# Attention with DMA transposes of x and of the q and k parts, and fillers whole in every second gap

## The chip, the cores and the metric

The kernel runs on one core of a Trainium2 chip. The metric is the device time of one execution in microseconds (us). Below, PE is TensorE (matrix products), ACT ScalarE, DVE VectorE, POOL GpSimd and SP SyncE, which here only issues DMAs.

## The reference

One layer on x of shape (16, 1024, 256): attention whose q, k, v and output projections are quaternion-linear, q and k normalised per quaternion, then a layer norm; then a mixture of experts with a shared expert, and a layer norm. The change touches the attention alone:

```python
q = quat_norm(quat_linear(x, qW, qb))
k = quat_norm(quat_linear(x, kW, kb))
v = quat_linear(x, vW, vb)
q_, k_, v_ = (t.reshape(B, T, H, Dh) for t in (q, k, v))      # H = 16, Dh = 16
scores = jnp.einsum('bthd,bshd->bhts', q_, k_) * scale
scores = scores + jnp.mean(jnp.sin(J[:T])) * 0.1
attn = jax.nn.softmax(scores, axis=-1)
out = jnp.einsum('bhts,bshd->bthd', attn, v_).reshape(B, T, D)
x = _layernorm(x + quat_linear(out, oW, ob), axis=-1)
```

## The kernel before

The attention works batch by batch (16 batches `b` of 1024 tokens, which are 8 tiles of 128 tokens) and within a batch in four head groups `hg` of four heads; `g = 4*b + hg` counts the 64 groups. The second stage, `feed_forward`, follows the attention and is the same in both kernels.

A group is a chain of 32 steps. In each, PE writes scores of two heads for 128 keys and 512 queries into one of the two banks of `psS` (line 750, two products side by side), ACT takes the exp of the bank into `prob` (line 379), and for each two exps PE makes two times four products with v, "PV", into `psO` (line 762). Scores n+1 may be written when exp n-1 has been read. PE does its instructions in the order in which they are written.

Between the scores stand 16 gaps (slots) per group, one for each two exps. In them PE does the fillers: the preparation of two tiles, a and b, of the next batch, and two parts of the output product of groups before. For a tile of 128 tokens the preparation is:

- SP loads x in pairs of tiles into `x_tile` (`load_x`, line 241), DVE finds a power of two to scale by (`scale_of_x`, lines 429 to 440), POOL splits x into a high and a low f16 part in `x_parts` (`split_x`, lines 295 to 299).
- PE turns the parts (`transposes_x`, line 704, four transposes against an identity matrix into the bank `pr0`), DVE copies the result to `xT` (`take_x`, line 492).
- PE makes q, k and v from it (`project`, line 711, six products each; q and k into bank `pr1`, v into `pr0`).
- DVE reads q and k (`take_qk`, line 497), makes the quaternion norms (lines 510 to 514 and `rsqrt`, lines 60 to 71), normalises (line 523) and writes high and low f16 parts, four blocks of 16 per head, to `parts` (lines 526 to 538). This row of steps is called the q/k chain of a tile below; its last step is `kdup`. v is read by line 505 into `v_all`.
- PE turns the parts of q and of k (`transposes_qk`, line 727, eight transposes each into `pr1` and `pr0`), and DVE copies them to `q_mov` and `k_stat` (lines 542 and 546), from which the scores are made. For batch 0, in the prologue, ACT makes these copies and the one of xT (lines 384 to 391).

DVE also turns `psO` (line 557, two halves), divides (lines 564, 566), turns the quotient to `ot` in groups 0 and 2 (line 569), adds the two output parts of a group to `y` (`add_proj`, line 576), and makes the layer norm of the batch before: `ln_stats` in group 2 (line 582), `ln_rstd` and `ln_out` in group 3 (line 596). POOL stages v for the next group (lines 344 and 346, `v_stat`), and in group 0 adds the output bias to the eight tiles of `y` (line 358), once SP has loaded `y` (line 258). SP stores a finished batch in `store` (line 267).

The order on each engine is written out by hand in `body`; which filler stands in which slot is the table `SLOT`. Batches 1 to 12 run in a hardware loop of two batches a turn, the others are unrolled. The last batch has no preparation.

Of the kernel before, what the change touches and what calls it, by code (L numbers as in the profile page):

```python
# [32 lines left out]
P = 128  # L33
# [3 lines left out]
ST = T // P  # L37
# [57 lines left out]
def attention(nc, x, qW, qb, kW, kb, vW, vb, oW, ob, J, x1):  # L95
    xrows = x.rearrange("b t d -> (b t) d")
    with ExitStack() as ctx:
# [6 lines left out]
        kst = sb("k_stat", [P, 2, HEADS // 2, T], F16)  # L104
        qmv = sb("q_mov", [P, 2, HEADS // 2, T], F16)
# [11 lines left out]
        xT = sb("xT", [P, 2, 2, P], F16)  # L117
# [9 lines left out]
        parts = sb("parts", [P, 2, HEADS, 4, DH], F16)  # L127
# [7 lines left out]
        id16 = sb("id16", [P, P], F16)  # L135
# [21 lines left out]
        pr0h = pr0[:].bitcast(F16)  # L157
        pr1h = pr1[:].bitcast(F16)
        psOh = psO[:].bitcast(F16)
# [21 lines left out]
        PE_X = Steps(sem("pe_x"), ["xT"])  # L181
        PE_QKV = Steps(sem("pe_qkv"), ["q", "k", "v"])
        PE_T = Steps(sem("pe_t"), ["qT", "kT"])

        X_COPIED = Steps(sem("x_copied"), ["xT"])
        DV_QKV = Steps(sem("dve_qkv"), ["qk", "sq", "n2a", "n2", *RSQRT, "v", "norm", "qhi", "khi", "qlo", "klo", "qdup", "kdup"])
        T_COPIED = Steps(sem("t_copied"), ["qT", "kT"])
# [33 lines left out]
        def pairs_ahead(hg, edge):  # L221
# [8 lines left out]
        SLOT = {"x^T a": 0, "q a": 1, "k a": 3, "v a": 5, "x^T b": 6, "out 0": 7, "q^T a": 8, "q b": 9,  # L230
                "k^T a": 9, "k b": 10, "v b": 11, "out 1": 13, "q^T b": 15, "k^T b": 15}

        @block.sync
        def _(sp):
# [7 lines left out]

            def prologue():
# [7 lines left out]
                for w in range(1, 6):  # L251
                    load_x(w)
# [28 lines left out]
        def _(pool):  # L281
# [4 lines left out]
            link(nc.gpsimd.tensor_copy(id16[:], id32[:]))  # L286
            assert count[0] == POOL_IDS

            def split_x(w, k):
# [3 lines left out]
                if not (isinstance(w, int) and w == 0):  # L293
                    PE_X.wait(pool, w * 2 - 1, "xT")
# [53 lines left out]
            def body(g, hg, b, par, edge):  # L348
                if hg == 0:
                    DV_QKV.wait(pool, b * ST + ST - 1, "v")  # L350
# [12 lines left out]
        def _(act):  # L363
# [18 lines left out]
            def copy_x(u, k):  # L382
                PE_X.wait(act, u, "xT")
                nc.scalar.copy(xT[:].rearrange("p t a b -> p (t a b)"), psOh[:, k, 0:512]).then_inc(X_COPIED.sem, 1)

            def copy_transposes(u):
                tok = bass.ds(u * P, P)
                PE_T.wait(act, u, "qT")
                nc.scalar.copy(qmv[:, 0, :, tok], pr1h.rearrange("p (a t) -> p a t", t=P)).then_inc(T_COPIED.sem, 1)
                PE_T.wait(act, u, "kT")  # L390
                nc.scalar.copy(kst[:, 0, :, tok], pr0h.rearrange("p (a t) -> p a t", t=P)).then_inc(T_COPIED.sem, 1)

            def prologue():
                def pair(a, more):
                    PE_QKV.wait(act, a, "v")
                    copy_x(a + 1, 1)
                    copy_transposes(a)
                    PE_QKV.wait(act, a + 1, "v")
                    if more:
                        copy_x(a + 2, 0)  # L400
                    copy_transposes(a + 1)
                copy_x(0, 0)
                with act.Fori(0, 3) as r:
                    pair(r * 2, True)
                pair(6, False)
            each_iteration(act, prologue, body, lambda: None)
# [1050 lines left out]
```

## Time and profile before

| | us |
|---|---|
| median of 3 runs | 4197.84 (4197.75 to 4200.39) |
| the profiled execution | 4198.49 |
| its span, first to last instruction | 4196.3 |
| PE busy | 3965.5 |
| DVE busy | 3301.7 |
| ACT busy | 2570.2 |
| POOL busy | 555.6 |

Busy times are sums over the whole span. An engine that is busy for most of the span need not be what the end waits for in each stage; the attention takes about the first 2465 us of the span, and its engines are read apart from the rest. The granted clock is the share of full speed that TensorE was given.

### The profile page before, as it was taken

The page shows a single profiled execution, that of the slowest core. Times are in us where ns is not written, and L with a number is a line of the kernel's source. Part 1 is how long each engine was busy: PE and PEld are TensorE (multiplying, and loading weights), DVE is VectorE, ACT ScalarE, POOL GpSimd, SP SyncE. Part 2 cuts the span into 40 slices and gives each one's busy share as a digit, 9 for nine tenths or more (in the row PEclk, how much of TensorE's full clock was granted, in tenths as well). Part 3 has the DMA queues.
Part 4 walks back from the last instruction along what each step waited for, and adds up shares of the span by engine and source line. Part 5 has one row for each costly group of instructions (what it writes and reads, how often), then busy time and mean ns, then how long its engine had stood idle before and what let it go on. Part 6 is the DMA issues. An engine that isn't in the chain of part 4 may idle for free. (4 is left out here: it accounts for less than half of the span.)

```text
span 4196.3 us, 86196 instructions
## 1 busy us (share of the span) xinstructions
PE 3965.5 (94%) x28058; PEld 1826.0 (44%) x28058; DVE 3301.7 (79%) x8765; ACT 2570.2 (61%) x3008; POOL 555.6 (13%) x1396
## 2 busy tenths in 40 slices
PE   4899999999999999999999968999999999999998
PEld 2233333333333333333333224666666666666665
DVE  8678778778878777877887337888888888888887
ACT  1788888888888888888888943333333333333332
POOL 3222222122122122212212100000000000000000
PEclk7999999999999999999999988999999999999999
DMA  1000000000000000000000020000000000000000
GB/s 30 13 19 26 12 30 29 6 30 29 10 27 30 27 9 29 30 9 26 29 29 6 21 76 11 21 20 21 20 20 20 20 20 20 20 20 20 20 20 21
DMA packets 98665, 94.42 MB, mean 23 GB/s; under 512 B 13392, under 2 KB 98016, under 8 KB 98272
## 3 DMA queue, kind: packets, MB, share of 16 engines
q1 hardware_dynamic: 91184, 86.81, 6.5%
q10 hardware_dynamic: 7088, 3.02, 0.3%
q8 instruction: 169, 2.77, 0.3%
q14 instruction: 224, 1.84, 0.1%
HBM read 56.25 MB, written 33.55 MB: 21 GB/s over the span
## 5 line engine op out<-in xcount | busy, mean ns | idle before, releaser
L379 ACT ACTIVATE prob<-psS 128x1024 f32<-128x1024 f32 x2048 | 2004.9, 1025 | 340.6 <-PE psS L750 333.4
L762 PE MATMUL psO<-prob,v_stat 128*32 128x512 f32 x8192 | 1093.6, 606 | 0.4 <-ACT prob L379 0.4
L1084 ACT ACTIVATE sig<-psG,unscale 128x512 f32<-128x512 f32 x384 | 263.8, 687 | 1097.6 <-PE psG L1368 1097.6
L750 PE MATMUL psS<-q_mov,k_stat 64*128 64x512 f16 x4096 | 764.6, 386 | 27.8 <-issue 13.2
L750 PEld LDWEIGHTS psS<-q_mov,k_stat 64*128 64x128 f16 x4096 | 196.0, 92 | 1080.6 <-ACT prob L379 678.8
L1368 PE MATMUL psG<-xT,w_f 128*128 128x512 f16 x2304 | 561.1, 380 | 18.2 <-DVE w_f L1135 18.2
L1388 PE MATMUL psD<-w_f,hid 128*128 128x256 f16 x4608 | 565.6, 273 | 0.3 <-DVE hid L1146 0.3
L1368 PE MATMUL psU<-xT,w_f 128*128 128x512 f16 x2304 | 561.2, 380 | 0.0
L1388 PEld LDWEIGHTS psD<-w_f,hid 128*128 128x128 f16 x4608 | 450.7, 98 | 128.8 <-DVE hid L1146 0.6
L1235 DVE SCALAR_TENSOR_TENSOR sig<-psG,unscale,sig 128x512 f32<-128x512 f32 x384 | 286.7, 747 | 206.4 <-ACT sig L1084 193.3
L1368 PEld LDWEIGHTS psU<-xT,w_f 128*128 128x128 f16 x2304 | 225.8, 98 | 272.8 <-issue 1.7
L1368 PEld LDWEIGHTS psG<-xT,w_f 128*128 128x128 f16 x2304 | 224.5, 99 | 207.6 <-DVE w_f L1135 18.5
L711 PE MATMUL pr<-wqkv,xT 128*128 128x256 f16 x2160 | 299.7, 275 | 0.0
L1245 DVE SCALAR_TENSOR_TENSOR hid<-psU,unscale,sig 128x512 f32<-128x512 f32 x384 | 285.9, 744 | 1.0 <-PE psU L1368 1.0
L762 PEld LDWEIGHTS psO<-prob,v_stat 128*32 128x32 f32 x8192 | 161.2, 108 | 237.9 <-issue 225.4
L1146 DVE TENSOR_TENSOR hid<-hid 128x512 f16<-128x512 f32 x384 | 261.9, 682 | 1.5 <-ACT hid L1063 0.7
L344 POOL TENSOR_TENSOR pspare<-id 128x1 f32<-128x1 f32 x504 | 121.2, 241 | 973.2 <-PE psO L762 756.9
L1063 ACT CAST hid<-hid 128x512 f16<-128x512 f32 x384 | 234.1, 610 | 20.6 <-DVE hid L1250 15.5
L711 PEld LDWEIGHTS pr<-wqkv,xT 128*128 128x128 f16 x2160 | 182.3, 98 | 98.8 <-issue 81.9
L497 DVE SCALAR_TENSOR_TENSOR qkb<-pr,x_un,bqkv 128x512 f32<-128x512 f32 x120 | 90.1, 751 | 155.2 <-PE pr L711 155.2
L1250 DVE TENSOR_TENSOR hid<-hid,psC 128x512 f32<-128x512 f32 x256 | 176.2, 688 | 26.6
L727 PE MATMUL pr<-id,parts 128*128 128x128 f16 x2048 | 152.3, 225 | 34.5 <-DVE parts L536 33.3
(192 smaller groups left out, 3882.9 us busy)
## 6 DMA issues: line engine op xcount, KB each, us to landing
x_tile<-in_L_attn_x SPq DMA_DIRECT2D x64, 256.0 KB, 2.6
y<-in_L_attn_x SPq DMA_DIRECT2D x16, 1024.0 KB, 5.3
x<-y SPq DMA_DIRECT2D x16, 1024.0 KB, 4.4
xb<-x SPq DMA_DIRECT2D x32, 512.0 KB, 3.8
out<-yb SPq DMA_DIRECT2D x32, 512.0 KB, 3.0
w_f<-in_L_ffn_gate_w SPq DMA_DIRECT2D x2, 512.0 KB, 14.4
w_f<-in_L_ffn_up_w ACTq DMA_DIRECT2D x2, 512.0 KB, 15.5
w_f<-in_L_ffn_down_w SPq DMA_DIRECT2D x1, 1024.0 KB, 14.1
```

The lines of the kernel that those rows point to most:

```text
L379: nc.scalar.activation(prob[:, n % 8, :], psS[:, n % 2, :], ACT.Exp, scale=DH ** -0.5 / (QS * QS)).then_inc(exp_done, 1)
L711: mm = pe.matmul(out_, xT[:, xp, a, :], wqkv[:, wp, a, m, :], start=(a == 0 and xp == wp), stop=(a == 1 and wp == 1), skip_group_check=True)
L750: mm = pe.matmul(psS[:, n % 2, 512 * e:512 * e + 512], kst[r, par, pair, P * s:P * s + P], qmv[r, par, pair, 512 * h:512 * h + 512], start ...
L762: mm = pe.matmul(psO[32 * j:32 * j + 32, h, :], vstat[:, s, j].rearrange("p a d -> p (a d)"), prob[:, (4 * s + 2 * h + j // 2) % 8, 512 * ...
L1063: nc.scalar.copy(hid16[:, c % 4, 0, :], hid[:, c % 2, :]).then_inc(high_done, 1)
L1084: nc.scalar.activation(sig[:, c % 2, :], psG[:, c % 2, :], ACT.Sigmoid, scale=unscale[:, 0:1]).then_inc(sig_done, 1)
L1146: V.tensor_tensor(hid16[:, c % 4, 1, :], hid[:, c % 2, :], hid16[:, c % 4, 0, :], ALU.subtract).then_inc(low_done, 1)
L1235: step(DV_C, V.scalar_tensor_tensor(out=sig[:, c % 2], in0=psG[:, c % 2], scalar=unscale[:, 0:1], in1=sig[:, c % 2], op0=ALU.mult, op1=ALU ...
L1245: step(DV_C, V.scalar_tensor_tensor(out=hid[:, c % 2], in0=psU[:, c % 2], scalar=unscale[:, 1:2], in1=sig[:, c % 2], op0=ALU.mult, op1=ALU ...
L1250: step(DV_C, V.tensor_tensor(hid[:, c % 2], hid[:, c % 2], psC[:], ALU.mult))
L1368: mm = pe.matmul(ps_[:, c % 2, :], w_[:, wp, a, c, :], xT16[:, k, xp, a, :], start=(a == 0 and wp == xp), stop=(a == 1 and wp == 1))
L1388: mm = pe.matmul(psD[:, s // 2, D * (s % 2):D * (s % 2) + D], hid16[:, c % 4, hp, P * s:P * s + P], wd16[:, wp, c, :], start=(c == 0 and s ...
```

## The change

Two things change in the attention. The turns of x's parts and of the q and k parts are made by DMAs from SBUF to SBUF that SP issues (`dma_start_transpose`): one for a pair of x tiles (128 x 1024 f16, 256 KB) and one for q and k of a tile together (128 x 2048 f16, 512 KB). PE's transposes, their PSUM banks and all the copies out of them on DVE and ACT go. `xT` and `parts` become double buffers; q and k lie in one array `qk`. And the fillers stand in a new order, each whole in an odd slot, the even slots empty: q a, k a, q b, k b, out 0, out 1, v a, v b. v of tile a lies in the first half of `pr0` and v of tile b in the second. DVE's order in a group follows: both q/k chains one behind the other, then both additions, then the reads of v.

The core of the diff:

```diff
-        SLOT = {"x^T a": 0, "q a": 1, "k a": 3, "v a": 5, "x^T b": 6, "out 0": 7, "q^T a": 8, "q b": 9,
-                "k^T a": 9, "k b": 10, "v b": 11, "out 1": 13, "q^T b": 15, "k^T b": 15}
+        PIECES = ("q a", "k a", "q b", "k b", "out 0", "out 1", "v a", "v b")
...
+            def turn_x(w, k):
+
+                PL_X.wait(sp, w, "lo")
+                sp.sem_inc(sp_passed, 1)
+                if not (isinstance(w, int) and w < 2):
+                    PE_V.wait(sp, 2 * (w - 2) + 1, "v")
+                    sp.sem_inc(sp_passed, 1)
+                sp.dma_start_transpose(xT[:, k].rearrange("p k t a b -> p (k t a) b"),
+                                       x16[:].rearrange("p k t d -> p (k t d)")).then_inc(x_turned, 16)
+
+            def turn_qk(u, k, par, s):
+
+                DV_QKV.wait(sp, u, "kdup")
+                sp.sem_inc(sp_passed, 1)
+                sp.dma_start_transpose(qk[:, par, :, :, s * P:s * P + P].rearrange("p m a t -> p (m a) t"),
+                                       parts[:, k].rearrange("p m h s d -> p (m h s d)")).then_inc(turned[k], 16)
...
             def body(g, hg, b, par, edge):
+                if pairs_ahead(hg, edge):
+                    turn_x(g + 5, (hg + 1) % 2)
+                if pairs_ahead(hg, edge) > 1:
+                    load_x(g + 6)
                 if hg == 0:
                     if edge != "first":
                         sp.wait_ge(x1_stored, b * 16)
                     sp.dma_start(ysb[:, par], token_tiles(xrows, b)).then_inc(y_loaded, 16)
-                if pairs_ahead(hg, edge) > 1:
-                    load_x(g + 6)
+                if edge != "last":
+                    turn_qk((g + 4) * 2, 0, 1 - par, hg * 2)
+                    turn_qk((g + 4) * 2 + 1, 1, 1 - par, hg * 2 + 1)
...
+                if free is not None:
+                    dve.wait_ge(turned[buf], free)
+                step(S, V.tensor_copy(parts[:, buf, 0, :, 0, :], q))
...
                 if prep:
-                    take_qk(ua, 0, hg % 2)
-                    squares(ua)
-                    inverse_norms(ua)
-                    take_v(ua, 0, hg % 2, nxt, hg * 2, staged)
-                    normalise(ua)
-                    take_x(ub)
-                    low_parts(ua)
+                    for k, u in enumerate((ua, ub)):
+                        take_qk(u, k, hg % 2)
+                        squares(u)
+                        inverse_norms(u)
+                        normalise(u, k, 16 * (g + 4))
+                        low_parts(u, k)
                 if two:
                     if hg == 2:
                         dve.wait_ge(y_biased, b * ST + ST)
                     add_proj(pr, po, two[0])
...
+                    add_proj(pr, po, two[1])
                 if norm_1:
                     ln_mean(b - 1)
+                if prep:
+                    take_v(ua, 0, hg % 2, nxt, hg * 2, staged)
                 if norm_2:
-                    ln_out(b - 1, 1 - par, range(ST // 2))
+                    ln_out(b - 1, 1 - par)
                 if prep:
...
                     take_v(ub, 1, hg % 2, nxt, hg * 2 + 1, staged)
...
+                piece, half = PIECES[slot // 2], range(2) if slot % 2 else ()
+                if not half:
+                    return
...
+                if prep and piece == "q b":
+                    if opens:
+                        DV_QKV.wait(pe, ua, "qk")
+                    project_qk(0, 1, buf, half)
...
+                if prep and piece == "v a":
+                    if opens and two:
                         added(pr, two[0])
...
                 if hg == 0:
-                    T_COPIED.wait(pe, b * ST + ST - 1, "qT")
+                    for k in range(2):
+                        pe.wait_ge(turned[k], 16 * (b * 4 + 4))
```

The first place is PE in the middle of the last group of batch 0, from the seventh gap on. Before, after the filler of x^T b, the rows were these (line 704 turns x, 735 is an output part, 727 turns q or k, 711 is a projection):

```order
L704 MATMUL pr<-id,x_parts 128x128 x4
L750 MATMUL psS<-q_mov,k_stat 128x512 x2
L762 MATMUL psO<-prob,v_stat 32x512 x4
L750 MATMUL psS<-q_mov,k_stat 128x512 x2
L735 MATMUL pr<-wo,ot 128x256 x2
L750 MATMUL psS<-q_mov,k_stat 128x512 x2
L762 MATMUL psO<-prob,v_stat 32x512 x4
L750 MATMUL psS<-q_mov,k_stat 128x512 x2
L727 MATMUL pr<-id,parts 128x128 x8
L750 MATMUL psS<-q_mov,k_stat 128x512 x2
L762 MATMUL psO<-prob,v_stat 32x512 x4
```

In the changed kernel the same group reads, from k b on (line 662 is a projection, 681 an output part, 697 the scores, 709 PV):

```order
L662 MATMUL pr<-wqkv,xT 128x256 x6
L697 MATMUL psS<-qk 128x512 x2
L709 MATMUL psO<-prob,v_stat 32x512 x4
L697 MATMUL psS<-qk 128x512 x4
L709 MATMUL psO<-prob,v_stat 32x512 x4
L697 MATMUL psS<-qk 128x512 x2
L681 MATMUL pr<-wo,ot 128x256 x2
L697 MATMUL psS<-qk 128x512 x2
L709 MATMUL psO<-prob,v_stat 32x512 x4
L697 MATMUL psS<-qk 128x512 x4
```

Before, each of these gaps held a filler and the turns stood among them; now a gap with a filler and an empty one (the scores `x4`) alternate.

The second place is DVE at the end of a group, here group 3 of batch 0. Before, the last steps of tile b's chain and what followed were:

```order
L505 SCALAR_TENSOR_TENSOR v_all<-pr,x_unv,bqkv 128x256
L576 TENSOR_TENSOR y<-y,pr 128x512
L523 TENSOR_TENSOR qkn<-qkb,rn 128x512
L526 CAST parts<-qkn 128x16x16
L527 CAST parts<-qkn 128x16x16
L532 TENSOR_TENSOR parts<-qkn,parts 128x16x16
L534 TENSOR_TENSOR parts<-qkn,parts 128x16x16
L536 COPY parts<-parts 128x32x16
L538 COPY parts<-parts 128x16x32
L542 COPY q_mov<-pr 128x8x128
L546 COPY k_stat<-pr 128x8x128
```

Now (lines 558 the additions to y, 493 the reads of v):

```order
L511 TENSOR_TENSOR qkn<-qkb,rn 128x512
L516 CAST parts<-qkn 128x16x16
L517 CAST parts<-qkn 128x16x16
L522 TENSOR_TENSOR parts<-qkn,parts 128x16x16
L524 TENSOR_TENSOR parts<-qkn,parts 128x16x16
L526 COPY parts<-parts 128x32x16
L528 COPY parts<-parts 128x16x32
L558 TENSOR_TENSOR y<-y,pr 128x512 x2
L493 SCALAR_TENSOR_TENSOR v_all<-pr,x_unv,bqkv 128x256 x2
```

The copies of q and k are gone, and both additions and both reads of v stand behind the second chain.

The third place is SP's queue in group 0 of a batch in the loop. It held a load of y and one of x; now it holds (lines 245 and 252 are the turns, 236 the load of x, 278 the load of y):

```order
L245 DMA_TRANSPOSE xT<-x_parts 128x8x128
L236 ISA
L236 DMA x_tile<-in_L_attn_x 128x2x256
L277 REGISTER_ALU
L278 ISA
L278 DMA y<-in_L_attn_x 128x8x256
L81 ISA
L252 DMA_TRANSPOSE qk<-parts 128x16x128
L81 ISA
L252 DMA_TRANSPOSE qk<-parts 128x16x128
```

The load of y, which stood first in a batch, now stands behind the turn of x.

## Rows read from the trace of the kernel before

**Rows 1.** The page: busy us of each engine, share of the span, instructions.
```profile
PE 3965.5 (94%) x28058; PEld 1826.0 (44%) x28058; DVE 3301.7 (79%) x8765; ACT 2570.2 (61%) x3008; POOL 555.6 (13%) x1396
```
**Rows 2.** Windows: busy us of PE, PEld, DVE, ACT, POOL; clock; DMA share; GB/s.
```profile
600.00:1200.00 600.00, 577.39 (x4466) 198.65 (x4462) 475.83 (x1264) 507.55 (x518) 135.00 (x338) 1.00 0.07 23
...
2400.00:2450.00 50.00, 45.87 (x318) 10.84 (x314) 15.05 (x50) 48.04 (x52) 3.29 (x18) 1.00 0.00 1
```
**Rows 3.** Waits in 600:1800: us in total, times, longest.
```profile
ACT prob L379 <- PE psS L750: 181.7, 453, 3.4
...
PE pr L704 <- DVE v_all L505: 26.0, 32, 0.9
```
**Rows 4.** Timeline of SP, stores of two batches: start us, duration.
```profile
1303.46 0.40 SPq L267 DMA_DIRECT2D x<-y  x1
...
1450.44 0.40 SPq L267 DMA_DIRECT2D x<-y  x1
```
**Rows 5.** Timeline, exps on ACT: start us, duration, count.
```profile
1199.54 3.77 ACT L379 ACTIVATE prob<-psS 128x1024 f32<-128x1024 f32 x4 [0.37 <-PE psS L750]
...
1203.53 3.77 ACT L379 ACTIVATE prob<-psS 128x1024 f32<-128x1024 f32 x4 [0.22 <-PE psS L750]
...
1207.59 1.02 ACT L379 ACTIVATE prob<-psS 128x1024 f32<-128x1024 f32 x1 [0.29 <-PE psS L750]
...
1223.31 3.92 ACT L379 ACTIVATE prob<-psS 128x1024 f32<-128x1024 f32 x4 [0.37 <-PE psS L750]
...
1227.60 3.86 ACT L379 ACTIVATE prob<-psS 128x1024 f32<-128x1024 f32 x4 [0.37 <-PE psS L750]
...
2428.56 17.83 ACT L379 ACTIVATE prob<-psS 128x1024 f32<-128x1024 f32 x19 [0.29 <-PE psS L750]
```
**Rows 6.** Timeline: PE's turns, and one of DVE's copies of them.
```profile
1208.24 0.40 PE L704 MATMUL pr<-id,x_parts 128*128 128x128 f16 x4 [0.77 <-DVE v_all L505]
...
1213.28 0.62 PE L727 MATMUL pr<-id,parts 128*128 128x128 f16 x8
...
1213.93 0.69 DVE L542 COPY q_mov<-pr 128x1024 f16<-128x1024 f16 x1 [0.31 <-PE pr L727]
...
1229.00 1.07 PE L727 MATMUL pr<-id,parts 128*128 128x128 f16 x16
```
**Rows 7.** Timeline of DVE: chain start and end, second turn, scale, statistics, ln_out.
```profile
64.86 0.74 DVE L497 SCALAR_TENSOR_TENSOR qkb<-psS,x_un,bqkv 128x512 f32<-128x512 f32 x1
...
73.35 0.68 DVE L429 TENSOR_REDUCE x_pow<-x_tile 128x2 f32<-128x512 f32 x1
...
1160.08 0.72 DVE L557 STREAM_TRANSPOSE osb<-psO 128x512 f32<-128x512 f32 x1 [1.96 <-PE psO L762]
...
1163.51 0.22 DVE L440 TENSOR_SCALAR x_unv<-x_pow,wq_unv 128x2 f32<-128x2 f32 x1
...
1235.50 2.67 DVE L582 BATCH_NORM_STATS2 st<-y 128x6 f32<-128x256 f32 x8
...
1151.34 1.42 DVE L596 TENSOR_SCALAR y<-y,mv,rstd 128x256 f32<-128x256 f32 x4
```
**Rows 8.** Timeline: POOL's bias steps, and DVE under them and later.
```profile
1175.50 6.02 POOL L358 TENSOR_TENSOR y<-y,bo 128x256 f32<-128x256 f32 x8
...
1176.48 0.82 DVE L538 COPY parts<-parts 128x512 f16<-128x512 f16 x1
...
1191.82 0.29 DVE L538 COPY parts<-parts 128x512 f16<-128x512 f16 x1
```
**Rows 9.** Page: queues (packets, MB, engines' share); issues (KB, us to landing).
```profile
q1 hardware_dynamic: 91184, 86.81, 6.5%
q10 hardware_dynamic: 7088, 3.02, 0.3%
...
x_tile<-in_L_attn_x SPq DMA_DIRECT2D x64, 256.0 KB, 2.6
y<-in_L_attn_x SPq DMA_DIRECT2D x16, 1024.0 KB, 5.3
```

More of the change, by code:

```diff
@@ L380, in body @@
                                          scale=DH ** -0.5 / (QS * QS)).then_inc(exp_done, 1)
[L382 to L406, printed above, removed]
+            each_iteration(act, lambda: None, body, lambda: None)
         @block.vector
@@ L720, in project_v @@
-            def project_v(u, v=pr0):
-                project(2, v[:, 0:D])
-            def transposes_qk(u, m):
-                DV_QKV.wait(pe, u, "kdup" if m else "qdup")
-                for a in range(HEADS // 2):
-                    blk = parts[:, m, 2 * a:2 * a + 2].rearrange("p h s d -> p (h s d)")
-                    mm = pe.transpose((pr0h if m else pr1h)[:, P * a:P * a + P], blk, id16[:])
-                mm.then_inc(PE_T.sem, 1)
-            def out_proj(pr, hp, i):
+                return mm
@@ L732, in out_proj, with project_qk, project_v @@
+            def project_qk(m, k, buf, half):
+                mm = project(m, k, buf, pr1[:, D * m:D * m + D], half)
+                if 1 in half:
+                    mm.then_inc(PE_QK.sem, 1)
+            def project_v(k, buf, half):
+                mm = project(2, k, buf, pr0[:, D * k:D * k + D], half)
+                if 1 in half:
+                    mm.then_inc(PE_V.sem, 1)
+            def out_proj(pr, hp, i, half=range(2)):
                 bank, t0 = OGROUPS[i]
                 DV_OT.wait(pe, pr, "n0" if t0 < 4 else "n1")
-                for t in range(2):
+                for t in half:
@@ new lines, in filler @@
+                if two and piece == "out 1":
+                    if opens and prep:
+                        DV_QKV.wait(pe, ub, "qk")
+                    elif opens:
+                        added(pr, two[1] - 2)
+                    out_proj(pr, hp, two[1], half)
+                if prep and piece == "v a":
+                    if opens and two:
+                        added(pr, two[0])
+                    elif opens and hg:
+                        DV_V.wait(pe, ua - 1, "v")
+                    project_v(0, buf, half)
@@ L848, in body @@
+                if prep and piece == "v b":
+                    project_v(1, buf, half)
             def body(g, hg, b, par, edge):
@@ L850, in body @@
                 if hg == 0:
-                    T_COPIED.wait(pe, b * ST + ST - 1, "qT")
+                    for k in range(2):
+                        pe.wait_ge(turned[k], 16 * (b * 4 + 4))
                 for s in range(ST):
-                    if hg == 0 and s == ST - 1:
-                        T_COPIED.wait(pe, b * ST + ST - 1, "kT")
                     for j in range(4):
```

231 lines of the change are left out of this document (75 added, 156 removed).

## The prediction

> **What bounds the kernel now.** The page's first part comes first [rows 1]: TensorE (PE) is busy 94% of the span, far ahead of the rest. The feed-forward stage, which begins after the last store of the attention, is not touched, so the attention is read apart. The windows [rows 2] show, in its steady part, 577 of 600 us busy on PE, 508 on ScalarE (ACT) and 476 on VectorE (DVE), at a granted clock of 1.00, which is the 2.4 GHz level. The waits [rows 3] say what this costs: the exp on ACT stands idle 182 us in 1200 behind the scores of PE. One batch takes 146.98 us from store to store where no loop turn lies between [rows 4], so a group of 32 exps takes 36.75 us.
>
> The timeline [rows 5] shows how a filler costs time. Scores have two banks, so a filler between two scores delays the next exp. Four exps with one empty and one projection-filled gap take 3.99 and 4.06 us, mean 4.03; with an output product as the filler 4.29. In the last batch, without fillers, 19 exps run in 17.83 us, 3.75 for four. So ACT is a floor of 30.0 us a group and the gaps of PE decide the rest. In 2400:2450 the clock is 1.00 with PE waiting in most gaps [rows 2], so lighter gaps do not lower it.
>
> **Taken away.** Per group PE loses two turns of x (0.40 us each) and four of q and k (two alone at 0.62, two together in 1.07) [rows 6]: 3.1 us. The wait of x^T b for v_all goes too, 26.0 us in 32 cases, 0.8 each [rows 3]. Together 3.9. DVE loses four copies of q or k (0.69 each) [rows 6], 2.8 us, and two of xT, half as many columns each.
>
> **What a group costs then.** Eight fillers stand in the odd gaps and eight gaps are empty. So a group is six pairs at 4.03 and two at 4.29: 32.8 us, and a batch 131.2. That agrees with 36.75 less 3.9. The extra of the loop turn stays.
>
> **New lateness on DVE.** DVE must now finish both q/k chains before it adds either output product, and v a waits for the first addition, as both use bank pr0. Count from a group's first score. Gap 5 (q b) comes at 10.0 us and gap 13 (v a) at 26.6, from the pairs above. A clean chain with v takes 73.35-64.86 = 8.5 us, v's read of half the columns of the first step about 0.4 of it, so 8.1 [rows 7]. From the second turn to the end of the scale is 3.65 us with one division and one turn of ot [rows 7]; a second division with its turn adds about 1.4. The second turn starts at 1.75, when the last PV of the group before is done. DVE is then free at 6.8 in groups 0 and 2, at 5.45 in 1 and 3. k a is there at 6.9.
> Group 1: start 6.9, both chains done at 23.1, plus contention below; nothing waits.
> Group 2: ln_stats adds 2.67 [rows 7] and the split of x on POOL, running at the same time, some 1 more (both this and the 2.4 below are estimates, from steps of 0.2 to 0.3 that the first grows as in [rows 8]): start 10.2, first read over at 10.95. q b waits 0.9. The first addition ends at 27.1, in time for the gap that has moved to 27.5.
> Group 3: twelve small steps of ln_rstd, 2.4, three of them under the split: start 9.8. q b waits 0.5. Chains end at 17.9 and 26.0.
> Group 0: DVE comes late. In group 3 ln_out (2.8 for eight tiles, twice 1.42 [rows 7]) stands between the two v reads, which begin only after gap 15. The second v read ends 2.6 into group 0, the turn of psO at 3.3, and the first PV wants its bank at 3.0: 0.4 late. DVE starts q/k at 8.7. Then POOL adds the output bias to y. Before it ran early, beside DVE's reads of PSUM. Now SP issues the load of y behind the turn and load of x, at about 11, it lands at 17 to 18, and eight POOL steps of together 6.0 us [rows 8] lie across the second chain. Under them a copy of parts takes 0.82 in place of 0.29 us, while the SBUF-to-SBUF steps are what the second chain is made of but for its first read. Some 7.5 steps grow by 0.5: 3.8. The chains end at 29.2, the addition at 29.9: v a waits 3.3.
> Sum 0.4+3.3+0.9+0.5 = 5.1 us a batch; the cover is the DVE's idle time before k a, and where more contention falls on groups 2 and 3, each us of it shows on PE.
>
> **The new DMAs.** No row shows a transposing DMA. Each q/k turn moves 512 KB as 2048 rows of 256 bytes, x half of that. From below: x_tile is 256 KB in 2.6 us, y 1024 KB in 5.3 [rows 9], so 3.5 ns a KB, and 512 KB take 3.5 us. By packets: queue q10 spent 0.3% of 16 engines' span on 7088 packets of 426 bytes, 28 ns each, q1 6.5% on 91184 of 952 bytes, 48 ns each. Sixteen of the latter on each engine are 0.8 of x_tile's 2.6, which leaves 1.8 fixed. 128 packets of 28 ns and 1.8 give 5.4 us. From above: if the data is written in pieces of 16 elements, there are 1024 per engine: 30.5 us. I take 5.4, since the rows are 256 bytes and q10's the nearest, and 3.6 for x.
> Both pages of numbers that bear on it stand by themselves. The Trainium skill (VectorE: DVE Perf Modes, The three transpose paths) has a 128x128 turn at 1309 ns by DMA against 390 by TensorE, and advises TensorE where the result may lie in PSUM; 16+16+8 blocks would then be an estimated 52 us a group, more than the 36.75 there are, some 940 us lost. The Trainium skill (DMA: Bandwidth & Descriptors, Latency and other measured facts) has 261 GB/s for such transfers, an estimated 2.0 us for 512 KB, by which all is hidden. No row before can settle it; the sum goes by 5.4.
> All DMAs on SP's one queue: x turn after POOL's split (needed a group later), load of x, y, then q/k a at kdup a and b at kdup b. Only at a batch's end does somebody wait at once: the next batch's first score wants all turns. In group 3 b is ready at 26.0 and lands at 31.4; the batch starts at 33.3. Cover 7.3 us: no cost. DVE's own wait for a free buffer of parts is a group old.
>
> **Sum.** (146.98 - 131.2 - 5.1) = 10.7 us a batch, 15 batches with preparation: 160.5. Batch 0 has no output products in its first groups, so not group 0's wait: 3.7 more. The last batch and the feed-forward stage stay. The prologue stays DVE-bound; at its end the double turn and two copies took about 1.07 and twice 0.69, 2.5 us, by the loop's rows [rows 6], the DMA takes 5.4: 2.9 lost. The profiled execution takes 4198.49 us (span 4196.3), 0.65 over the median of the runs. 4198.5-160.5-3.7+2.9 = 4037.2, said as 4037.
>
> **Rivals.**
> (B) The DVE waits do not come, because contention falls on idle time. For: DVE is busy only 476 of 600 us [rows 2], and loses 3 us of work a group. Against: its work before q/k is in a row. All 5.1 us return: 76 us, 3961.
> (C) Turns are slower, and the batch's end waits. If a turn is longer than 7.8, b queues behind a and lands at 17.9+2T; the wait is 2T-15.6 us a batch. At 10 us: 66 us, 4103; at 13: 4193. For: twice the packets of anything here in one transfer; against: the DMA engines stand 93% idle [rows 2].
> (D) The DMA engines become the bound, slower than before. A group then takes 2.5 turns. The batch-end wait eats the gain of 10.7 at T = 13.1 us, that is the deciding point, and above 14.7 every group is longer than 36.75. By the skill's 1309 ns it would be 52 us a group and some 5130 in all; at the upper bound of 28.7 us engine time it is 71.8 a group, (71.8-36.75)x60 = 2100 more, 6300. For: small written pieces; against: the source rows are whole 256-byte rows.
> (E) What PE gives back is lost in other waits, no change: it takes 10 us more a batch than counted.
>
> **Chances.** Forecast, 3995 to 4085: 0.46. B, under 3995: 0.14. C, 4085 to 4190: 0.18. D 0.18. E 0.04. The range 3955 to 4195 holds the forecast, B down to its 3961, C to the end (T = 13) and half of E. Within 0.2% (8 us) is about what a measurement of this kernel can tell from no change. Faster 0.78, same 0.04, slower 0.18.
>
> **What would show it.** Right: batches about 136 us from store to store; four exps in 4.0 to 4.3; no PE wait at gap 13 save in group 0, there about 3 us behind the addition to y; POOL's bias steps under the second chain; q/k turns landing in 4 to 8 us. Wrong: first scores of batches waiting on a DMA, landings above 8 us, a DMA share above a half, or PE waiting for DVE in groups 1 to 3 by more than 1 us.

## The result, and the profile after

| | before | after |
|---|---|---|
| median us | 4198.16 (4197.75 to 4200.39, 4 runs) | 4026.5 (4021.83 to 4030.51, 4 runs) |
| the profiled execution | 4198.49 | 4025.83 |
| its span | 4196.3 | 4023.9 |

The ratio is 0.9585, 95% interval 0.9573 to 0.9597: faster by 4.1%, 10.5 us below the forecast of 4037.

The page after: busy times, which answer to [rows 1], and the DMA queue and issues, which answer to [rows 9] (packets, MB, share of 16 engines; KB, us to landing).

```profile
PE 3781.5 (94%) x25370; PEld 1667.2 (41%) x25498; DVE 3086.8 (77%) x8405; ACT 2495.5 (62%) x2984; POOL 540.8 (13%) x1395
...
q1 hardware_dynamic: 425008, 170.72, 16.6%
...
qk<-parts SPq DMA_TRANSPOSE x128, 3.7
xT<-x_parts SPq DMA_TRANSPOSE x64, 2.7
```

PE is busy 94% of both spans, and that figure says nothing of the gain. New is the last pair: a turn of q and k lands 3.7 us after its issue, one of x after 2.7. The busy times show what went: 184 us on PE, 215 on DVE.

The windows after, which answer to [rows 2] (busy us of PE, PEld, DVE, ACT, POOL; clock; DMA share; GB/s):

```profile
600.00:1200.00 600.00, 579.71 (x4128) 174.59 (x4126) 458.88 (x1286) 533.17 (x560) 135.76 (x353) 0.99 0.26 62
```

ACT does more of its work in the same 600 us, 533 against 508; that is the speed-up. The DMA engines went from a share of 0.07 to 0.26, far from a bound. Stores on SP mark the batches, as in [rows 4]:

```profile
1208.93 0.40 SPq L288 DMA_DIRECT2D x<-y  x1
1345.23 0.40 SPq L288 DMA_DIRECT2D x<-y  x1
1483.67 0.40 SPq L288 DMA_DIRECT2D x<-y  x1
1619.90 0.40 SPq L288 DMA_DIRECT2D x<-y  x1
1759.69 0.40 SPq L288 DMA_DIRECT2D x<-y  x1
```

A batch without a loop turn takes 136.30 us (1208.93 to 1345.23) and 136.23; one with a turn 138.44 and 139.79. The store of a batch is issued near the end of the batch behind it. Where the 172.4 us of span came from, stretch by stretch, from stores and first instructions of both traces:

| stretch | before | after | gained |
|---|---|---|---|
| to the first exp | 119.09 | 116.57 | 2.5 |
| to the store of batch 0 (batches 0 and 1) | 292.4 | 267.5 | 24.9 |
| the next ten batches | 1485.9 | 1375.7 | 110.3 |
| three more | 439.0 | 404.0 | 34.9 |
| to the store of batch 14 (the last batch) | 124.1 | 117.9 | 6.2 |
| to the first load of the feed-forward stage | 26.2 | 27.1 | -0.9 |
| the feed-forward stage | 1709.6 | 1715.1 | -5.5 |

(In the loop a store now comes 1.5 us behind the first exp of the batch after next, before it came 1.5 us ahead of it. So batches 0 and 1 gained 3.0 us more than the 24.9, and what follows the store of batch 13 gained 3.0 less than its stretches show.)

The waits after, in 600:1800, which answer to [rows 3] (us in total, times, longest):

```profile
ACT prob L398 <- PE psS L697: 131.7, 313, 4.5
...
PE pr L662 <- DVE y L558: 18.8, 9, 2.8
...
PE pr L662 <- DVE qkb L485: 10.9, 18, 0.9
```

ACT's wait for scores fell by 50 us, the row of x^T b for v_all is gone, and in its place PE waits for DVE nine times, once a batch, behind an addition to y, and twice a batch, 0.6 us each, behind DVE's read of the bank of q and k. No row of this stretch names a DMA turn. The timeline of group 0 of one batch, SP, ACT, POOL, DVE and PE (its first score is at 1206.89):

```profile
1216.82 1.23 SPq L245 DMA_TRANSPOSE xT<-x_parts  x1
...
1207.41 3.77 ACT L398 ACTIVATE prob<-psS 128x1024 f32<-128x1024 f32 x4 [0.30 <-PE psS L697]
1211.40 3.77 ACT L398 ACTIVATE prob<-psS 128x1024 f32<-128x1024 f32 x4 [0.22 <-PE psS L697]
1215.47 3.78 ACT L398 ACTIVATE prob<-psS 128x1024 f32<-128x1024 f32 x4 [0.29 <-PE psS L697]
...
1223.53 3.92 ACT L398 ACTIVATE prob<-psS 128x1024 f32<-128x1024 f32 x4 [0.30 <-PE psS L697]
1227.82 3.92 ACT L398 ACTIVATE prob<-psS 128x1024 f32<-128x1024 f32 x4 [0.37 <-PE psS L697]
...
1224.41 6.29 POOL L377 TENSOR_TENSOR y<-y,bo 128x256 f32<-128x256 f32 x8 [7.84 <-DMA y<-in_L_attn_x]
...
1218.72 0.29 DVE L67 TENSOR_TENSOR n<-rn 128x128 f32<-128x128 f32 x1
...
1229.40 0.71 DVE L67 TENSOR_TENSOR n<-rn 128x128 f32<-128x128 f32 x1
...
1235.60 1.28 DVE L558 TENSOR_TENSOR y<-y,pr 128x512 f32<-128x512 f32 x2
...
1236.34 0.83 PE L662 MATMUL pr<-wqkv,xT 128*128 128x256 f16 x6 [2.76 <-DVE y L558]
...
1237.53 1.02 ACT L398 ACTIVATE prob<-psS 128x1024 f32<-128x1024 f32 x1 [2.56 <-PE psS L697]
1239.58 1.94 ACT L398 ACTIVATE prob<-psS 128x1024 f32<-128x1024 f32 x2 [1.03 <-PE psS L697]
...
1244.46 3.77 ACT L398 ACTIVATE prob<-psS 128x1024 f32<-128x1024 f32 x4 [0.39 <-PE psS L697]
...
1277.23 3.77 ACT L398 ACTIVATE prob<-psS 128x1024 f32<-128x1024 f32 x4 [0.31 <-PE psS L697]
...
1310.58 3.77 ACT L398 ACTIVATE prob<-psS 128x1024 f32<-128x1024 f32 x4 [0.30 <-PE psS L697]
```

Four exps from start to start take 3.99 and 4.07 with a projection (1207.41, 1211.40, 1215.47), mean 4.03, and 4.29 with an output part (1223.53 to 1227.82). Under POOL's eight bias steps, from 17.5 us after the group's first score, the same small DVE step takes 0.71 instead of 0.29. Both additions together take 1.28 from 1235.60; the first frees the bank, 29.4 after the group's first score, PE has waited 2.76 us for it, and ACT then 2.56 for its score and 1.03 for the next. The second of these stands in a stretch of lower clock. Two windows, one behind this wait and one behind the wait of an earlier batch, with the rows of that earlier wait:

```profile
1237.90:1241.30 3.40, 3.40 (x20) 0.33 (x12) 0.00 (x0) 2.37 (x3) 0.00 (x0) 0.50 0.35 79
686.40:692.00 5.60, 5.60 (x46) 1.93 (x46) 1.18 (x3) 4.06 (x5) 0.37 (x2) 1.00 0.41 94
...
686.37 0.83 PE L662 MATMUL pr<-wqkv,xT 128*128 128x256 f16 x6 [2.56 <-DVE y L558]
...
687.56 1.02 ACT L398 ACTIVATE prob<-psS 128x1024 f32<-128x1024 f32 x1 [2.37 <-PE psS L697]
```

After PE had stood idle for 2.76 us, the granted clock of TensorE was 0.50 from 1237.9 to 1241.3, the 1.2 GHz level, and PE's products in it took longer (eight PV products 1.78 us instead of 1.06). After the idle 2.56 us that ended at 686.37 it stayed at 1.00, and ACT lost those 2.4 us and no more: that group 0 takes 35.3 us. The last rows of ACT give the groups: the same place in the next three groups is at 1244.46, 1277.23 and 1310.58. Group 0 takes 37.05 us, group 1 32.77, group 2 33.35, and 33.13 are left of the batch for group 3. A group that waits for nothing was forecast at 32.8.

### The profile page after: what moved, and what is told of

The parts are those of the page before. It is cut to its first block and busy times, and to the rows that moved or that the text cites. A ratio compares the mean times of both kernels' runs of the same rounds, so it can differ in the third digit from the quotient of the medians.

```text
span 4023.9 us, 80271 instructions
## 1 busy us (share of the span) xinstructions
PE 3781.5 (94%) x25370; PEld 1667.2 (41%) x25498; DVE 3086.8 (77%) x8405; ACT 2495.5 (62%) x2984; POOL 540.8 (13%) x1395
## 3 DMA queue, kind: packets, MB, share of 16 engines
q1 hardware_dynamic: 425008, 170.72, 16.6%
## 5 line engine op out<-in xcount | busy, mean ns | idle before, releaser
L398 ACT ACTIVATE prob<-psS 128x1024 f32<-128x1024 f32 x2048 | 1950.2, 1028 | 328.2 <-PE psS L697 320.1
L697 PE MATMUL psS<-qk 64*128 64x512 f16 x4096 | 748.3, 389 | 51.5 <-DMA qk<-parts 24.9
L697 PEld LDWEIGHTS psS<-qk 64*128 64x128 f16 x4096 | 195.1, 93 | 1145.1 <-ACT prob L398 864.1
L1301 PE MATMUL psG<-xT,w_f 128*128 128x512 f16 x2304 | 561.1, 380 | 18.0 <-DVE w_f L1068 17.9
L493 DVE SCALAR_TENSOR_TENSOR v_all<-pr,x_unv,bqkv 128x256 f32<-128x256 f32 x120 | 53.8, 480 | 313.1 <-PE pr L662 313.1
L539 DVE STREAM_TRANSPOSE osb<-psO 128x512 f32<-128x512 f32 x128 | 90.6, 713 | 110.5 <-PE psO L709 106.9
```

Of the source, the lines that this page charges most:

```text
L398: nc.scalar.activation(prob[:, n % 8, :], psS[:, n % 2, :], ACT.Exp, scale=DH ** -0.5 / (QS * QS)).then_inc(exp_done, 1)
L697: mm = pe.matmul(psS[:, n % 2, 512 * e:512 * e + 512], qk[r, par, 1, pair, P * s:P * s + P], qk[r, par, 0, pair, 512 * h:512 * h + 512], s ...
L1301: mm = pe.matmul(ps_[:, c % 2, :], w_[:, wp, a, c, :], xT16[:, k, xp, a, :], start=(a == 0 and wp == xp), stop=(a == 1 and wp == 1))
```

## The experiments

Each changes the changed kernel, or an earlier version where it says so, in one thing; "this ratio" is against the kernel before, as above.

**POOL's bias steps late.** The eight steps leave group 0 for groups 1 and 2, behind the staging of v.

```diff
                     stage_v(g, hg, par, s, hg == 0 and edge == "first")
+                    if s == ST - 2 and hg in (1, 2):
+                        if hg == 1:
+                            pool.wait_ge(y_loaded, b * 16 + 16)
+                        for t in range(4 * hg - 4, 4 * hg):
+                            nc.gpsimd.tensor_tensor(ysb[:, par, t], ysb[:, par, t], bo[:], ALU.add).then_inc(y_biased, 1)
...
-                if hg == 0:
-                    pool.wait_ge(y_loaded, b * 16 + 16)
-                    for s in range(ST):
-                        nc.gpsimd.tensor_tensor(ysb[:, par, s], ysb[:, par, s], bo[:], ALU.add).then_inc(y_biased, 1)
```

> The changed kernel (4026 us) with POOL's eight bias additions to y moved: four into group 1 and four into group 2, each behind the seventh staging of v, which POOL reaches near the end of the group before, when DVE stands idle ahead of the reads of v. Theory (the wait of v a in group 0 comes from bias steps lying on DVE's second q/k chain): the wait of 2.8 to 3.1 us at gap 13 of group 0 goes, 15 times, 42 to 46 us: 3980 to 3985. Rival 1 (POOL slows whatever DVE does, wherever it is put): the wait turns up in group 1 or 2 at 1.5 to 3 us, 4000 to 4026. Rival 2 (the order of DVE's work alone makes the lateness): the wait stays, 4026.

Measured: 3983.45 us (3978.69 to 3984.42), this ratio 0.9476 (0.9463 to 0.9489), 43 us below the changed kernel. The waits in 600:1800 keep of PE behind the additions only this, and the stores are 132.0 us apart:

```profile
PEld pr L663 <- DVE y L559: 2.7, 12, 0.2
```

```profile
1188.29 0.40 SPq L288 DMA_DIRECT2D x<-y  x1
...
1320.29 0.40 SPq L288 DMA_DIRECT2D x<-y  x1
```

The wait of group 0 is made by the bias steps that run beside the chains. A batch without a loop turn gets 4.3 us back, which is what group 0 took over 32.8, the wait and the slow clock behind it. The whole kernel gets 43 us, not fifteen times 4.3: the five batches with a loop turn between stores 1 and 10 take 137.4 us on average, only 1.7 less than the 139.1 of the changed kernel.

**The load of y ahead of the turn and load of x.** The forecast had put the collision down to the load of y standing late in SP's queue.

```diff
-                if pairs_ahead(hg, edge):
-                    turn_x(g + 5, (hg + 1) % 2)
-                if pairs_ahead(hg, edge) > 1:
-                    load_x(g + 6)
                 if hg == 0:
...
                     sp.dma_start(ysb[:, par], token_tiles(xrows, b)).then_inc(y_loaded, 16)
+                if pairs_ahead(hg, edge):
+                    turn_x(g + 5, (hg + 1) % 2)
+                if pairs_ahead(hg, edge) > 1:
+                    load_x(g + 6)
```

> The changed kernel (4026 us), with SP's load of y ahead of the turn and load of x again, as in the kernel before. Theory (the bias steps slow whatever part of DVE's chain they lie on, and DVE has no idle time between its two chains in group 0, so an earlier load moves the loss from the second chain to the first): the wait of v a in group 0 stays at 2 to 3 us, the time within 15 us of 4026. Rival (my account as forecast: it is the late load of y that brings the bias onto the chain, and before it lay beside harmless reads): the wait goes, 40 us less, 3985.

Measured: 4033.28 us (4031.91 to 4036.52), this ratio 0.9604 (0.959 to 0.9619), an interval that overlaps that of the changed kernel. POOL's steps come earlier and wait for the load 2 us instead of 8, and PE waits as before; timeline of POOL and PE, then the waits in 600:1800:

```profile
1221.80 5.93 POOL L377 TENSOR_TENSOR y<-y,bo 128x256 f32<-128x256 f32 x8 [1.99 <-DMA y<-in_L_attn_x]
...
1239.73 1.46 PE L662 MATMUL pr<-wqkv,xT 128*128 128x256 f16 x6 [2.91 <-DVE y L558]
```

```profile
PE pr L662 <- DVE y L558: 20.1, 9, 3.0
```

That part of the account falls. The kernel before had already shown it, as there the steps began no earlier in the batch, 17.2 us behind its first exp (1304.92), where the changed kernel has 17.0:

```profile
1322.16 6.03 POOL L358 TENSOR_TENSOR y<-y,bo 128x256 f32<-128x256 f32 x8
```

DVE's two chains stand in one row without a pause, so a step that grows in the first delays the addition as much as one in the second. Moving the steps off both chains helps.

**The norm late too.** On top of the first experiment, DVE's `ln_stats` and `ln_rstd` go from ahead of the chains to behind the additions, and `ln_out` from between the two reads of v to ahead of both.

```diff
-                if norm_1:
-                    ln_stats(b - 1, 1 - par)
-                if norm_2:
-                    ln_rstd(b - 1)
                 if prep:
...
                 if norm_1:
+                    ln_stats(b - 1, 1 - par)
                     ln_mean(b - 1)
-                if prep:
-                    take_v(ua, 0, hg % 2, nxt, hg * 2, staged)
                 if norm_2:
+                    ln_rstd(b - 1)
                     ln_out(b - 1, 1 - par)
                 if prep:
+                    take_v(ua, 0, hg % 2, nxt, hg * 2, staged)
```

> The kernel of e1_bias_late (3983 us), with the layer norm's steps on DVE moved as well: ln_stats of group 2 and ln_rstd of group 3 stand behind both q/k chains and both additions, and ln_out wholly ahead of the reads of v, where DVE waits 4.6 us for PE. Theory (q b waits 0.5 us, its weight load 0.8, in groups 2 and 3 because these steps stand ahead of the first read of q and k, and DVE is late into group 0 because of ln_out): both waits go and the first turn of psO comes in time, 0.7 to 1.2 us a batch, 15 times: 3965 to 3973. Rival (the pair of gaps is the floor already and what one wait gives back another takes): within 5 us of 3983.

Measured: 3970.39 us (3967.62 to 3971.98), this ratio 0.9453 (0.944 to 0.9466), the fastest version of this study. Stores on SP, 131.0 us apart:

```profile
1180.20 0.40 SPq L288 DMA_DIRECT2D x<-y  x1
...
1311.23 0.40 SPq L288 DMA_DIRECT2D x<-y  x1
```

So the waits of groups 2 and 3 were real too, 1.0 us a batch (132.0 less 131.0); with them gone the batch is at the 131.0 that the pairs of exps alone give (4 x (6 x 4.03 + 2 x 4.29); the forecast had rounded to 131.2). Of the 16.6 us between the profiled executions of this and the first experiment 7.0 are not from this: the feed-forward stage takes 1708.4 us here and 1715.4 there (below).

**Lighter or heavier fillers: projections twice.** The q and k projections are made twice in their gaps, with the same result.

```diff
+                    project(0, 0, buf, pr1[:, 0:D])
                     project_qk(0, 0, buf, half)
                 if prep and piece == "k a":
+                    project(1, 0, buf, pr1[:, D:2 * D])
                     project_qk(1, 0, buf, half)
```

(and likewise for q b and k b)

> The changed kernel, with the projections of q a, k a, q b and k b each made twice in their gap, the same values into the same bank: 24 more products on PE a group, 0.77 us a gap and 3.1 us a group, which is what PE's transposes took before. Nothing else differs. Theory (PE's time in the gaps sets the pace, the copies on DVE and the places of the fillers do not): a pair of gaps goes from 4.03 to 4.8 us, 3.1 us a group in 60 groups, 185 us: 4200 to 4215, back to the kernel before. Rival (the gain came from the empty gaps or from DVE's lost copies, and ACT hides part of the PE time): less than 100 us more, under 4130.

Measured: 4119.34 us, this ratio 0.9805 (0.979 to 0.982). It costs 93 us, half of what was expected for PE as the bound. Two reasons stand in the trace. ACT's timeline has four exps in 4.65 us (three in 2.85, and one alone) rather than 4.8, and the waits for DVE, which had more time to finish, are gone:

```profile
1013.29 2.85 ACT L398 ACTIVATE prob<-psS 128x1024 f32<-128x1024 f32 x3 [0.37 <-PE psS L697]
...
1017.94 2.85 ACT L398 ACTIVATE prob<-psS 128x1024 f32<-128x1024 f32 x3 [0.37 <-PE psS L697]
```

```profile
PE pr L662 <- DVE y L558: 3.1, 7, 0.8
```

To tell the two apart the same doubling was made in the version with the norm late, where no wait for DVE is left to hide it:

> The kernel of e5_norm_late (3970 us), in which PE waits for DVE nowhere, with the projections of q a, k a, q b and k b made twice in their gap, as e2_fillers_twice did to the changed kernel (4026 to 4119, 93 us, not the 185 that PE's added time makes). Theory (part of the added PE time in e2 fell on waits for DVE that were there anyway, 5 us a batch; a pair of gaps with 12 projection products takes 4.65 us): without such waits to hide in, each doubled pair costs its 0.62 us in full, 4 a group, 60 groups, 149 us: 4110 to 4125, the time of e2. Rival (PE's time in gaps is worth half wherever it is added): 93 us more, 4063.

Measured: 4110.56 us (4105.18 to 4111.56), this ratio 0.9784 (0.9768 to 0.98): 140 us over the kernel without the doubling, where the changed kernel had paid 93. The rival, 93 us here too, falls. Of the 185 us that PE's added products make, 140 are paid once DVE is not late (the pair of gaps at 4.65 and not 4.8), and in the changed kernel 47 of these fell on time that DVE's waits and the clock behind them had cost anyway.

**Fillers in halves.** The same order of pieces, but half a piece in every gap, as a test of "whole, in every second gap".

```diff
-                piece, half = PIECES[slot // 2], range(2) if slot % 2 else ()
+                piece, half = PIECES[slot // 2], (slot % 2,)
```

> The changed kernel with each filler cut in two, its first half in the even gap and its second in the odd one. PE's work is the same. Theory (a group is bound by PE's sum, so the pair of gaps stays at 4.0 us wherever the filler stands; but the first halves come 1.6 to 2 us earlier and wait longer for DVE): pairs of gaps unchanged or 0.1 us shorter, and longer waits for DVE, q b in groups 0, 2 and 3 by 1.5 us or more, v a in groups 0 and 2 by 1.5: 5 us a batch or more, 4090 to 4130. Rival (two banks of scores let a short filler hide entirely, a long one not): pairs near 3.8, 6 us a batch shorter each group, under 4000.

Measured: 4196.05 us (4187.06 to 4201.91), this ratio 0.9985 (0.9976 to 0.9995). This loses the whole gain: 170 us, where 104 were expected at most, and the rival, under 4000, did not come. ACT's timeline (twelve exps in a row; then behind output parts; then the late starts), the window behind the first late start, and the waits of 600:1800:

```profile
999.79 12.23 ACT L398 ACTIVATE prob<-psS 128x1024 f32<-128x1024 f32 x12
...
1177.62 1.94 ACT L398 ACTIVATE prob<-psS 128x1024 f32<-128x1024 f32 x2 [0.33 <-PE psS L697]
...
1185.76 1.02 ACT L398 ACTIVATE prob<-psS 128x1024 f32<-128x1024 f32 x1 [2.57 <-PE psS L697]
1188.24 2.02 ACT L398 ACTIVATE prob<-psS 128x1024 f32<-128x1024 f32 x2 [1.46 <-PE psS L697]
```

```profile
1185.35:1188.76 3.41, 3.41 (x15) 0.58 (x13) 0.00 (x0) 1.54 (x2) 0.36 (x2) 0.50 0.68 154
```

```profile
PE pr L662 <- DVE qkb L485: 40.3, 20, 2.7
...
PE pr L662 <- DVE y L558: 20.9, 8, 3.0
```

Four exps take 4.08 to 4.54 (4 x 1.02; twice 1.94 + 0.33) where whole fillers gave 4.03 and 4.29. A half begins one gap, 2 us, before its whole would and asks for DVE's result that much earlier. PE waits 61 us in the eight batches of the stretch, 7.7 a batch, where in the changed kernel it waited 29.7 us in 8.7 batches, 3.4. Behind most of the longer waits the clock falls as in the window above, in which ACT's second wait of 1.46 lies. The granted clock of 600:1800 is 0.97, that of the changed kernel 0.99; of 1200 us that is some 24 at full speed, 3 a batch. And the pairs are slower: group 1, which waits for nothing, takes 33.96 us against 32.8, some 4.6 a batch. Together that is 12 us a batch, and the average batch became 12 longer.

**More turns by DMA.** One, and then three, spare turns into a buffer that nobody reads go ahead of each turn of q and k.

```diff
+                for t in range(TURNS):
+                    sp.dma_start_transpose(dummy[:, k, t] if t < TURNS - 1 else
+                                           qk[:, par, :, :, s * P:s * P + P].rearrange("p m a t -> p (m a) t"),
+                                           parts[:, k].rearrange("p m h s d -> p (m h s d)")).then_inc(turned[k], 16)
```

> The changed kernel with one turn into a spare buffer ahead of each q/k turn, where e3_turns_four had three. Theory (cover of 6.7 us at the batch's end, a turn lands 3.7 to 4.4 us after its chain and each further one adds about 2): tile b lands some 6 us after its chain, still in time, nothing waits: within 6 us of 4026. Rival (each turn costs in proportion, 20 us for one if three cost 61): 4046.

> The changed kernel, with each q/k turn preceded by three turns of the same parts into spare buffers, so that the one that counts comes last in the queue. Theory (a turn is hidden as long as tile b's lands before the next batch starts, 6.7 us after its chain in the profile): three more turns of 512 KB at about 2 us each let b land some 10 us after its chain, or later since a's four turns are in the queue until then, so 3 to 5 us are waited at each batch's first score, 15 times, 45 to 75 us: 4070 to 4100. Rival 1 (DMA traffic beside the engines costs nothing and there is more cover than thought): within 10 us of 4026. Rival 2 (SBUF traffic of the turns slows the engines): every group grows, exps of over 1.03 us or DVE steps longer than before, above 4100.

Measured with two: 4031.14 us (4026.64 to 4034.54), this ratio 0.9596 (0.958 to 0.9612), no difference from the changed kernel, whose interval it overlaps. With four: 4087.45 us (4084.02 to 4092.06), this ratio 0.9728 (0.9713 to 0.9743), 61 us more. The windows and a wait of the kernel with four:

```profile
600.00:1200.00 600.00, 566.95 (x4020) 169.87 (x4012) 441.96 (x1227) 519.34 (x545) 134.63 (x355) 0.98 0.72 148
```

```profile
PE psS L701 <- DMA qk<-parts: 44.3, 8, 7.3
```

Even at a DMA share of 0.72 the exps ran as fast as before; what costs is the first score of each batch, which waits 5.5 us (44.3 in eight batches). The 61 us are 4.1 a batch, less than the wait, as PE's wait for the addition to y falls from 2.1 us (18.8 in nine) to 1.2 (9.5 in eight). So turns twice as long are hidden and turns four times as long are not: the forecast's cover at the end of a batch is the right picture, and its rival C the right warning.

**Padding DVE's program.** The feed-forward stage is 5.5 us longer though its program is the same. Its stores show one block after another at 51.50 before; after, blocks of 51.50 and 51.86 alternate. Timeline of SP after, and what DVE does in a block of the longer kind:

```profile
2483.73 0.39 SPq L944 DMA_DIRECT2D out<-yb  x1
2535.23 0.39 SPq L944 DMA_DIRECT2D out<-yb  x1
2587.09 0.38 SPq L944 DMA_DIRECT2D out<-yb  x1
```

```profile
2582.54 0.69 DVE L1183 TENSOR_TENSOR hid<-hid,psC 128x512 f32<-128x512 f32 x1 [0.46 <-DVE hid L1178]
```

DVE stands 0.46 us between two of its own instructions with nothing to wait for. In the version with the norm late all blocks are at 51.50. Instructions that do no work (increments of a semaphore that nobody reads) were put behind DVE's attention program in that version, first 46, then 23, to shift what follows.

```diff
                 ln_out(B - 1, 1)
+                for _ in range(46):
+                    dve.sem_inc(pad, 1)
```

> The kernel of e5_norm_late with 46 semaphore increments more at the end of DVE's attention program, which do no work but move DVE's feed-forward loop to the place, modulo 64, that it has in the kernel before. In the changed kernel two blocks of feed-forward tokens take 51.50 and 51.86 us in turn, where before all took 51.50, and DVE stands 0.46 us idle ahead of the same step once in two blocks. Theory (that gap comes from where DVE's instructions lie, which the attention's length shifts): all blocks 51.50, 5 us less than e5_norm_late. Rival (something of the attention's buffers or of the DMAs): blocks alternate as before the pad, no change.

> The same as e6_pad_46 with 23 increments instead of 46, for the profile alone. Theory (placement of DVE's instructions): the blocks of the feed-forward stage take other times than with 46 or with none, or the gap stands at another step. Rival (not placement): 51.50 and 51.86 in turn at the same step, as without a pad.

Measured: with 46, 3970.47 us, this ratio 0.9454: nothing changed, and the expectation's premise, that blocks alternate there, was wrong to begin with. With 23, in a single execution, 3991.56 us: blocks of 51.86 and 52.4 to 52.9. An idle time of its DVE timeline:

```profile
2991.70 0.69 DVE L1081 TENSOR_TENSOR hid<-hid 128x512 f16<-128x512 f32 x1 [1.44 <-issue]
```

23 idle instructions cost 21 us, twice that number none. By this one execution the number of DVE's instructions ahead of the stage moves it, and not the work in them; that it does so by the place where the later ones come to lie is argued, not shown. That the change itself altered this is the likely reading of its 5.5 us; the mechanism stays open.

## Why the prediction was right, and where its sizes were off

**Pairs of exps.** The forecast took 4.03 and 4.29 us from [rows 5] for the new order. After, they are 4.03 and 4.29, and the version without DVE's waits has a batch of 131.0 against the 131.2 of the sum. The doubled fillers show that PE's time in the gaps sets this time, at 0.62 us of ACT for 0.77 of PE.

**DVE's waits.** The sum had 5.1 us a batch: 3.7 in group 0, 0.9 in group 2, 0.5 in group 3. A batch is 136.30 against 136.3, and by the groups' lengths the losses were 4.2 in group 0, 0.5 in group 2 and 0.3 in group 3. That this comes to the same is in part luck. Of group 0's 3.7, the 0.4 for a late turn of psO did not come: DVE's turn begins at 1209.06 and its first half is over by the first PV at 1209.90. The wait of v a was 2.76 and not 3.3. In their place stand 1.5 us that the forecast had at nothing, the slow clock behind the wait: with it group 0 takes 37.05, in the batch where the clock stayed at 1.00 it takes 35.3, which is 32.8 and the wait of 2.56. The forecast had looked at the clock only where PE waits briefly in most gaps, and there rightly found 1.00. PE's wait for q b was 0.5 in groups 2 and 3 alike.

**Why group 0 is late.** The forecast's chain was due at 29.2 us and ended at 28.8. Its own terms (start 8.7, two chains of 8.1, 3.8 of growth) give 28.7, so the 0.5 by which the wait came out too long is a slip of the sum. The start of group 3, 9.8, does not follow from its terms either (5.45, 2.4 and about 1 give 8.9), but DVE was there at 9.7. The cause in group 0, the bias steps beside DVE's steps, is shown by moving them. Its account of why they are there, SP's late load of y, failed: loaded early, the wait stays, and before the change the steps had come no earlier. DVE has no pause between kdup a and kdup b, and the forecast should have counted the steps wherever on the two chains they lie.

**The turns.** Forecast 5.4 us to land; measured 3.7. The data is moved in the rows in which it is read: queue q1 has 334,000 packets more than before, and 128 turns of 2048 rows with 64 of 1024 are 328,000. The price of 28 ns a packet, taken from q10's, was too high; the step rested on it only through the cover. That was 7.3 by forecast; in the example the last turn is issued at 1199.94 and the next batch's first score comes at 1206.89, so 6.95. Doubled turns are hidden, fourfold ones wait 5.5.

The Trainium skill (VectorE: DVE Perf Modes, The three transpose paths) prices a 128x128 turn by DMA at 1309 ns, so the 16 blocks of one turn at an estimated 21 us. By that rule rival D would have come. The trace does not agree: the 16 blocks landed in 3.7 us, 230 ns a block with everything fixed in it. The Trainium skill (DMA: Bandwidth & Descriptors, Latency and other measured facts) gave an estimated 2.0 us by its 261 GB/s, nearer to the 3.7.

**The prologue.** The forecast lost 2.9 us, the run gained 2.5, one of the two largest errors of a single term. The last turn lands in 3.7 and not 5.4, which makes 1.7 of the 5.4 us. The rest is not followed up: the forecast compared only the last turns and copies with the DMA, and not the copies before them that also went.

**The sum.** Of the gain, 172.4 us for 161.3. The prologue gained 5.4 more than forecast and the feed-forward stage, held to be untouched, 5.5 less; that the two cancel is luck. Batches 0 and 1 gained 2.8 more (24.9 and the 3.0 of the later store, for 2 x 10.7 and 3.7), the next thirteen 6.1 more (145.2 for 139.1), and the last batch with the way to the feed-forward stage 2.3 (6.2 less 0.9 less 3.0, where nothing was forecast). The mechanism of the gain stood: the pairs of exps as forecast, and one late group in four.

**The rivals.** B, no waits at all, gave 3961, and its condition did not hold. The kernel in which both causes of the waits are moved ran in 3970, but its attention ends 51 us sooner than that of the changed kernel (first load of the feed-forward stage at 2257.40 for 2308.78) and not 76: the batches with a loop turn take part of it back, and the feed-forward stage gives 7. C sets in between doubled and fourfold turns; by its own formula, 2T - 15.6, the wait of 5.5 us stands for T = 10.6 (its terms, 17.9 and 33.3, give 15.4, which changes little). D and E did not come.

## What to carry to other kernels

Price a moved operation by what it takes from the engine whose gaps set the pace, and then look for the next engine in the same row: here a us of PE in a gap was worth 0.8 us where DVE was in time and 0.5 where it was not, and moving POOL's eight steps gave a quarter as much again as the whole change. Where an engine works through a long row without a pause, contention counts anywhere on it, not only next to the step that is late. A wait of PE can cost more than its own length: here one of 2.8 us was followed by a stretch at half the clock, and the two cost 4.2. A filler that two gaps share asks for its data one gap sooner, so whole fillers in every second gap leave the engines behind them more time.

## What the runs showed of the hardware that was not expected

- In 600:1800 of the changed kernel TensorE's granted clock fell from 1.00 to 0.50 at five of PE's nine waits for an addition to y, which lasted 2.0 to 2.8 us, and at the others it did not, the one of 2.56 us before 686.37 among them. In the timeline above the fall cost 1.5 us on top of the wait.
- Exps that follow each other without a wait overlap by 0.1 us: one alone takes 1.02, three 2.85, four 3.77, but twelve took 12.23 in the kernel with halves, 1.02 each. Read from the lengths, an exp that has to wait for its score, be it too briefly for the profile to show it, loses this overlap.
- A turn by DMA of 512 KB between SBUF buffers landed in 3.7 us, and in 4.2 with four queued; SP was occupied 1.2 to 1.9 us by the issue of one. At a DMA share of 0.72 the exps on ACT and their spacing between the waits stayed as they were.
- Small DVE steps between SBUF buffers take 0.29 us alone and 0.71 beside POOL's additions.
- Twenty-three DVE instructions that do no work, ahead of the feed-forward stage, made the kernel 21 us longer in one execution, and 46 made no difference.
- A turn of the hardware loop adds 2.3 to 4.1 us to a batch before (149.31 to 151.03 for 146.98), 2.1 to 4.0 after, and 5.2 to 7.4 in the version with the norm late, where it takes back part of the gain. Part of it is the clock. Of the four turns in 600:1800 of the kernel before, the two behind which the clock fell to 0.50 gave batches of 150.67 and 150.31, the other two 149.31 and 149.70. With the norm late PE stood idle for up to 5.3 us at a turn, and the clock was low for longer:

```profile
1047.50:1054.30 6.80, 4.26 (x19) 1.08 (x20) 1.89 (x4) 2.64 (x3) 0.37 (x2) 0.50 0.02 5
```

Why the idle time at the turn grows stays open.
